# q and k of a windowed attention turned from the loaded tile, two heads on 96 rows instead of 128

### Which function is being tuned?

```python
q = im2cswin(conv2d(q, w_q5, b_q5, pad=2, groups=DIM) + cape)   # (window, head, token, 48)
k = im2cswin(conv2d(k, w_k5, b_k5, pad=2, groups=DIM) + cape)
vw = im2cswin(v)
q = q * SCALE
attn = jnp.einsum('whqd,whkd->whqk', q, k)
attn = jax.nn.softmax(attn, axis=-1)
out = jnp.einsum('whqk,whkd->whqd', attn, vw)
...
x = x + _L0_conv_ref(_gn(x), ...)
x = x + _L1_conv_ref(_gn(x), ...)
```

### Which lines change?

The copy on GpSimd and its packed tile are taken out. TensorE turns 96 columns (a pair of heads, 48 channels each) straight from the loaded tile, which it reads at a step of 16 elements. The turned q and k and their split parts stand on 96 rows. Where ScalarE and VectorE wrote k of a head to that head's own 64 rows, they now work on all 96 rows and multiply by a column of ones and zeros (`own`, loaded once), which also writes the zeros of the other head's rows. TensorE waits for the landing of the loads instead of the copy, and since it now picks the tile by the window's place in its image, its loop body covers the 16 windows of an image instead of 2 windows.

```diff
+    PR = 2 * HD
...
-        qk = [sb(f"c_qk{i}", [P, 2, 2, HEADS * HP]) for i in range(2)]
...
-        q_hi = [sb(f"c_q_hi{i}", [P, 2 * TOKENS], F32R) for i in range(2)]
+        q_hi = [sb(f"c_q_hi{i}", [PR, 2 * TOKENS], F32R) for i in range(2)]
...
-        kz_hi = [sb(f"c_kz_hi{i}", [P, 2, 2, TOKENS], F32R) for i in range(2)]
+        kz_hi = [sb(f"c_kz_hi{i}", [PR, 2, 2, TOKENS], F32R) for i in range(2)]
...
+        own = sb("c_own", [PR, 2])
...
-                        sp.wait_ge(qk_staged, (i - 1) * 16 + (h + 1) * HW)
+                        sp.wait_ge(turned, (i - 1) * 16 + (h + 1) * HW)
...
-            def stage_qk(i, w):
...
-                for s in range(2):
-                    dst = qk[p][:, s, :, :].rearrange("p b (h d) -> p b h d", h=HEADS)[:, :, :, 0:HD]
-                    m = pool.tensor_copy(dst, pair(rqk[h][:, s, :], w % HW))
-                m.then_inc(qk_staged, 1)
...
-            def turn(n, p):
-
-                pe.wait_ge(qk_staged, n + 1)
-                if not (isinstance(n, int) and n == 0):
+            def turn(i, w):
+
+                h, n = w // HW, i * 16 + w
+                if w % HW == 0:
+                    pe.wait_ge(qk_landed[h], i * 32 + 32)
+                if not (isinstance(i, int) and n == 0):
                     pe.wait_ge(turned_lo, n * 3)
                 for s in range(2):
                     for two in range(2):
                         for b in range(2):
-                            m = pe.transpose(ps_t[:, s, two * TOKENS + b * P:two * TOKENS + (b + 1) * P],
-                                             qk[p][:, s, b, two * P:(two + 1) * P], ident[:, :])
+                            heads = view(rqk[h][:, s, :], two * PR * WH + 2 * (w % HW) + b, [[WH, PR]])
+                            m = pe.transpose(ps_t[0:PR, s, two * TOKENS + b * P:two * TOKENS + (b + 1) * P],
+                                             heads, ident[:, :])
                 m.then_inc(turned, 1)
...
-            with pe.Fori(1, (WINDOWS - 2) // 2) as m:
-                n = m * 2
-                window(n, 0, False, 2)
-                window(n + 1, 1, False, 2)
...
+            with pe.Fori(1, IMAGES - 1) as i:
+                for w in range(2 * HW):
+                    window(i, w, False, 2)
...
-                act.activation(kz_hi[p][own(e), :, e, :], ps_t[own(e), 1, :].rearrange("p (a t) -> p a t", a=2),
-                               ACT.Copy).then_inc(turned_hi, 1)
+                act.activation(kz_hi[p][:, :, e, :], ps_t[0:PR, 1, :].rearrange("p (a t) -> p a t", a=2),
+                               ACT.Copy, scale=own[:, e:e + 1]).then_inc(turned_hi, 1)
...
-                dve.wait_ge(turned_hi, n * 3 + (2 + e))
-                dve.tensor_tensor(kz_lo[p][own(e), :, e, :], ps_t[own(e), 1, :].rearrange("p (a t) -> p a t", a=2),
-                                  kz_hi[p][own(e), :, e, :].bitcast(F32), ALU.subtract).then_inc(turned_lo, 1)
+                dve.wait_ge(turned_hi, n * 3 + 3)
+                dve.scalar_tensor_tensor(kz_lo[p][:, :, e, :], ps_t[0:PR, 1, :].rearrange("p (a t) -> p a t", a=2),
+                                         own[:, e:e + 1], kz_hi[p][:, :, e, :].bitcast(F32),
+                                         ALU.mult, ALU.subtract).then_inc(turned_lo, 1)
```

More of the change, by code:

```diff
@@ L712, in attention_phase @@
         x1t = [sb(f"c_x1t{i}", [P, HALF]) for i in range(2)]
-        qk = [sb(f"c_qk{i}", [P, 2, 2, HEADS * HP]) for i in range(2)]
         vs = [sb(f"c_v{i}", [P, 2, HEADS, HP]) for i in range(2)]
-        q_hi = [sb(f"c_q_hi{i}", [P, 2 * TOKENS], F32R) for i in range(2)]
-        q_lo = [sb(f"c_q_lo{i}", [P, 2 * TOKENS], F32R) for i in range(2)]
-        kz_hi = [sb(f"c_kz_hi{i}", [P, 2, 2, TOKENS], F32R) for i in range(2)]
-        kz_lo = [sb(f"c_kz_lo{i}", [P, 2, 2, TOKENS], F32R) for i in range(2)]
+        q_hi = [sb(f"c_q_hi{i}", [PR, 2 * TOKENS], F32R) for i in range(2)]
+        q_lo = [sb(f"c_q_lo{i}", [PR, 2 * TOKENS], F32R) for i in range(2)]
+        kz_hi = [sb(f"c_kz_hi{i}", [PR, 2, 2, TOKENS], F32R) for i in range(2)]
+        kz_lo = [sb(f"c_kz_lo{i}", [PR, 2, 2, TOKENS], F32R) for i in range(2)]
+        own = sb("c_own", [PR, 2])
         prob = sb("c_prob", [P, 4, 2, TOKENS])
@@ L746, in attention_phase @@
         probs_sb = [sem(f"c_probs_sb{i}") for i in range(2)]
-        (id_landed, cleared, qk_staged, v_staged, cx_summed, x1_made, turned, turned_hi, turned_lo, scores,
+        (id_landed, cleared, v_staged, cx_summed, x1_made, turned, turned_hi, turned_lo, scores,
          maxed, expd, probs_turned, pv, out_sb, backed, inverted, scaled, bn_done) = (sem("c_" + n) for n in (
-             "id_landed", "cleared", "qk_staged", "v_staged", "cx_summed", "x1_made", "turned", "turned_hi",
+             "id_landed", "cleared", "v_staged", "cx_summed", "x1_made", "turned", "turned_hi",
              "turned_lo", "scores", "maxed", "expd", "probs_turned", "pv", "out_sb", "backed", "inverted", "scaled", "bn_done"))
         block = ctx.enter_context(nc.Block())
-        def own(e):
-            return slice(HP * e, HP * (e + 1))
         def pair(t, w):
@@ L765, in _ @@
             sp.dma_start(ident[:, :], a["ident"]).then_inc(id_landed, 16)
+            sp.dma_start(own[:, :], a["own"]).then_inc(id_landed, 16)
             def rows(t, i, h):
@@ L807, in _ @@
             for p in range(2):
-                pool.memset(qk[p][:, :, :, :], 0.0).then_inc(cleared, 1)
                 pool.memset(vs[p][:, :, :, :], 1.0).then_inc(cleared, 1)
-                pool.memset(kz_hi[p][:, :, :, :].bitcast(F32), 0.0).then_inc(cleared, 1)
-                pool.memset(kz_lo[p][:, :, :, :].bitcast(F32), 0.0).then_inc(cleared, 1)
                 pool.sem_inc(x1_stored[p], 16)
@@ L814, in _ @@
             pool.sem_inc(x1_made, 2)
-            pool.wait_ge(cleared, 8)
-            def stage_qk(i, w):
[L819 to L824, removed]
-                for s in range(2):
-                    dst = qk[p][:, s, :, :].rearrange("p b (h d) -> p b h d", h=HEADS)[:, :, :, 0:HD]
-                    m = pool.tensor_copy(dst, pair(rqk[h][:, s, :], w % HW))
-                m.then_inc(qk_staged, 1)
+            pool.wait_ge(cleared, 2)
             def stage_v(i, w):
@@ L861, in image @@
                 for w in range(2 * HW):
[L862 to L865, removed]
                     if w + 1 < 2 * HW:
@@ L875, in image @@
                         finish(i - 1, 2 * HW - 1)
-            stage_qk(0, 0)
-            stage_qk(0, 1)
             stage_v(0, 0)
@@ L952, in turn_back, with window @@
                 m.then_inc(backed, 1)
-            def window(n, p, first, ahead):
+            def window(i, w, first, ahead):
+                n, p = i * 16 + w, w % 2
                 for u in range(4):
@@ L966, in window @@
                         if ahead >= 2:
-                            turn(n + 2, p)
+                            turn(*((i, w + 2) if w + 2 < 2 * HW else (i + 1, w + 2 - 2 * HW)))
                     if u == 2:
@@ L971, in window @@
                         turn_back(n, 0)
-            pe.wait_ge(id_landed, 16)
+            pe.wait_ge(id_landed, 32)
             pe.sem_inc(probs_turned, 4)
@@ L976, in _ @@
             turn(0, 0)
-            turn(1, 1)
+            turn(0, 1)
             score(0, 0, 0)
             score(0, 1, 0)
-            window(0, 0, True, 2)
-            window(1, 1, False, 2)
-            with pe.Fori(1, (WINDOWS - 2) // 2) as m:
-                n = m * 2
-                window(n, 0, False, 2)
-                window(n + 1, 1, False, 2)
-            window(WINDOWS - 2, 0, False, 1)
-            window(WINDOWS - 1, 1, False, 0)
+            for w in range(2 * HW):
+                window(0, w, w == 0, 2)
+            with pe.Fori(1, IMAGES - 1) as i:
+                for w in range(2 * HW):
+                    window(i, w, False, 2)
+            for w in range(2 * HW):
+                window(IMAGES - 1, w, False, min(2, 2 * HW - 1 - w))
             weigh(WINDOWS - 1, 1, 1)
@@ L995, in upper_q @@
                 act.wait_ge(turned, n + 1)
-                act.activation(q_hi[p][:, :], ps_t[:, 0, :], ACT.Copy, scale=SCALE).then_inc(turned_hi, 1)
+                act.activation(q_hi[p][:, :], ps_t[0:PR, 0, :], ACT.Copy, scale=SCALE).then_inc(turned_hi, 1)
             def upper_k(n, p, e):
-                act.activation(kz_hi[p][own(e), :, e, :], ps_t[own(e), 1, :].rearrange("p (a t) -> p a t", a=2),
-                               ACT.Copy).then_inc(turned_hi, 1)
+                act.activation(kz_hi[p][:, :, e, :], ps_t[0:PR, 1, :].rearrange("p (a t) -> p a t", a=2),
+                               ACT.Copy, scale=own[:, e:e + 1]).then_inc(turned_hi, 1)
             def take_probs(n, h):
@@ L1021, in exps @@
                                    bias=nmax[:, h, b:b + 1]).then_inc(expd, 1)
+            act.wait_ge(id_landed, 32)
             def window(n, p, ahead, first=False):
@@ L1065, in lower_q @@
```

(11 more changed lines are left out.)

### What did one profiled run look like?

How to read it: one execution, slowest core, us unless ns; L and a number is a source line. 1 busy time by engine, 2 the same in 40 slices (tenths; PEclk the granted TensorE clock), 3 DMA queues, 4 the chain that set the end, 5 groups by cost and what they waited for, 6 DMA issues and landing times. The chain is left out here.

```text
span 14313.4 us, 230556 instructions
## 1 busy us (share of the span) xinstructions
PE 13110.7 (92%) x75776; PEld 10999.4 (77%) x75776; DVE 11895.8 (83%) x14129; ACT 8996.5 (63%) x11182; POOL 4830.0 (34%) x3792
## 2 busy tenths in 40 slices
PE   6888977777777789999999999969999999999999
PEld 5888866566555667777777777749999999999999
DVE  4444478898888978888888888879999999999999
ACT  5888854454444557777777777745555555555555
POOL 1111111111111146666666666633333333333332
PEclk9999999999999999999999999989999999999999
DMA  6999976666656655555555555544444444444443
GB/s 155 239 238 237 241 241 221 235 208 221 238 202 223 224 149 146 135 134 144 145 138 134 142 146 140 134 122 112 125 128 127 125 124 117 127 126 125 128 127 88
DMA packets 2103362, 2329.41 MB, mean 163 GB/s; under 512 B 212737, under 2 KB 1991745, under 8 KB 2044225
## 3 DMA queue, kind: packets, MB, share of 16 engines
q1 hardware_dynamic: 1860354, 1839.83, 43.8%
q0 software_dynamic: 242688, 486.86, 15.9%
HBM read 1507.09 MB, written 817.40 MB: 162 GB/s over the span
## 5 line engine op out<-in xcount | busy, mean ns | idle before, releaser
L77 PE MATMUL e_ps<-e_xh,e_th 128*128 128x480 f32 (+7 forms) x8640 | 2946.2, 341 | 68.4 <-DVE e_xl L1413 68.3
L79 PE MATMUL e_ps<-e_xh,e_tl 128*128 128x480 f32 (+7 forms) x8640 | 2954.9, 342 | 0.0
L78 PE MATMUL e_ps<-e_xl,e_th 128*128 128x480 f32 (+7 forms) x8640 | 2947.8, 341 | 0.0
L77 PE MATMUL b_ps<-b_xh,b_th 128*128 128x512 f32 (+1 forms) x3456 | 1424.6, 412 | 707.5 <-DVE b_xl L647 707.5
L1060 DVE TENSOR_REDUCE c_nmax<-c_ps_s 128x2 f32<-128x512 f32 x2048 | 1407.8, 687 | 759.2 <-PE c_ps_s L915 707.4
L1020 ACT ACTIVATE c_prob<-c_ps_s,c_nmax 128x256 f32<-128x256 f32 x4096 | 1717.1, 472 | 406.8 <-DVE c_nmax L1060 378.8
L77 PEld LDWEIGHTS e_ps<-e_xh,e_th 128*128 128x128 f32 x8640 | 1621.4, 188 | 154.3 <-DVE e_xl L1413 70.1
L1351 POOL TENSOR_TENSOR e_g<-e_t 128x3777 f32<-128x3777 f32 x192 | 1244.9, 6484 | 1433.1 <-DVE e_xl L1413 1404.1
L78 PEld LDWEIGHTS e_ps<-e_xl,e_th 128*128 128x128 f32 x8640 | 1623.7, 188 | 86.9
L79 PEld LDWEIGHTS e_ps<-e_xh,e_tl 128*128 128x128 f32 x8640 | 1622.0, 188 | 80.4
L1383 ACT ACTIVATE e_th<-e_g 128x1920 fp32r<-128x1920 f32 x384 | 1579.5, 4113 | 5.7 <-PE e_ps L79 2.1
(11 more groups left out here) (148 smaller groups left out, 29003.4 us busy)
## 6 DMA issues: line engine op xcount, KB each, us to landing
e_t<-kpad POOLq DMA_DIRECT2D x384, 944.8 KB, 10.5
b_t<-in_w POOLq DMA_DIRECT2D x576, 192.0 KB, 12.8
q<-a_tok SPq DMA_DIRECT2D x64, 1536.0 KB, 17.8
k<-a_tok SPq DMA_DIRECT2D x128, 768.0 KB, 12.5
v<-a_tok SPq DMA_DIRECT2D x64, 1536.0 KB, 15.7
b_raw_v<-v SPq DMA_DIRECT2D x24, 4096.0 KB, 27.2
b_raw_q<-q SPq DMA_DIRECT2D x24, 4096.0 KB, 17.3
b_raw_k<-k SPq DMA_DIRECT2D x24, 4096.0 KB, 29.3
```

The costliest lines, as they stand in the source:

```text
L77: pe.matmul(out, w_hi, x_hi, start=start, stop=False)
L78: pe.matmul(out, w_hi, x_lo, start=False, stop=False)
L79: return pe.matmul(out, w_lo, x_hi, start=False, stop=stop)
```

### How fast was the old version?

| what | value |
|---|---|
| median of 3 runs (lowest to highest) | 14324.24 us (14321.1 to 14330.78) |
| the profiled execution's own time | 14315.08 us |
| its span | 14313.4 us |
| mean granted TensorE clock | 0.982 |
| TensorE matmul, busy over the span | 13110.7 us (92%) |
| VectorE | 11895.8 us (83%) |
| ScalarE | 8996.5 us (63%) |
| GpSimd | 4830.0 us (34%) |
| attention, first to last transpose of q and k (start times) | 5126.7 to 9489.9 us |

### What happened to the run time?

New time over old: 1.0065, so slower.

The changed kernel took 14,412.65 us (median; 14,403.35 to 14,424.43), the kernel before 14,322.67 us beside it. The ratio is 1.0065 with an interval of 1.0047 to 1.0082, so it is slower by some 90 us. The profiled execution has a span of 14,412.7 us at a mean granted clock of 0.977 (0.982 before).

What follows compares the result with a forecast made beforehand. The prediction took TensorE to bound the attention, with the turn on its path. Its sum was 14,324 - 100 (fewer columns) + 35 (longer loop), about 14,260 us, with a range of 14,190 to 14,580 us.

Steps and rivals of the forecast that it cites:

- TensorE sets the pace of the attention: In the attention, TensorE was taken as the bound: busy 991.62 us of a sampled millisecond, VectorE 820.83, GpSimd 606.51.
- The turn's pitch follows the columns loaded, so 96 for 128 saves 100 us: In the turn's eight transposes on TensorE, 0.105 us each: 0.2 us saved a window, about 100 us over 512 windows.
- The long loop gives back at most 40 us: TensorE's attention loop over 16 windows instead of 2: issue idle of at most 40 us over 30 images, 35 in the sum.
- VectorE's new form costs the same, 681 ns for 684: VectorE's lower part of k: the three-operand form takes 681 ns against 684, so no change in time.
- If it ends slower, it is because of the reading at a step of 16: TensorE's loads at half speed: 0.42 us a window, about 14,570 us; nearly as likely as the gain, slower given 0.40.
- The copies that leave GpSimd are worth nothing by themselves: Two GpSimd copies in the attention, 1.7 us a window, release nothing late; removing them alone should be worth nothing.

### Why the prediction went the wrong way

The forecast was a gain, 14,260 us: 100 us less for transposes of 96 columns and 35 more for the longer loop. The kernel took 14,412.65 us, a loss of 90.

The main cause of the loss is the loop of 16 windows on TensorE. With that loop alone put into the kernel before, the attention grew by 74.0 us, where the whole change made it grow by 90.2; with the short loop put back into the changed kernel (the transposes then read one resident tile) it shrank by 67.3 us. At each of the 29 image boundaries looked at, TensorE sat idle for 3.5 us (102.8 us in all) with nothing to wait for but instructions, 311 more packets came on the queue that fetches them, and in the changed kernel the clock then fell to 1.2 GHz for a while. A body of 4 windows, at 14 packets against 11, had neither repeated fetches nor stalls; a body of 32 halved the stalls while the fetched bytes stayed nearly the same. So the stall belongs to a jump back whose target is no longer held; that is inferred from the packets and the stalls coming and going together. That the added packets are TensorE's is inferred from their coming and going with its loop. The Trainium skill, page "Runtime: NRT & Kernel Launch", section "Instruction fetch mechanics", has this rule: a taken branch whose target lies outside the window that is held waits until the target's page has been fetched. The rows agree, 3.5 us at each jump. The same section of the Trainium skill gives TensorE an instruction memory of 128 KiB (131 KB), but calls the held window two pages, which at its 16 KiB a page are 33 KB. The rows do not decide between these sizes. With 4 windows in the body, 6 windows of code more (ahead of, in and behind the loop) came with 3 packets more of 16.4 KB each; with 16 windows, 506 windows more fetched in all came with 311. That is an estimate of 8 to 10 KB a window, 131 to 161 KB for the 16 windows that stalled and 33 to 40 KB for the 4 that did not.

How the prediction's steps fared:

- *TensorE sets the pace of the attention.* It held in the main: a 3.88 us stall of TensorE gave VectorE a wait of 4.38 us. It was not TensorE alone, since shorter operations of ScalarE and VectorE also shortened the attention (below).
- *The turn's pitch follows the columns loaded, so 96 for 128 saves 100 us.* This step failed. The stretch from a turn to the next score was 0.85 us before and 0.87 after (means over all turns 0.82 and 0.84). With the 96 columns read densely each load took 126 ns where one of 128 columns took 141, yet from the first of eight loads to the next score's load it was 0.82 us in both. The columns loaded are not what sets the pitch; what does was not tried.
- *The long loop gives back at most 40 us.* This term was mis-sized: by itself the loop made the attention 74.0 us longer, where the sum had 35. With the saving above, which did not come, it turned the sign. It was taken from VectorE's own loop over an image, 1.4 us a jump (1.2 over a longer stretch, 36.0 us in 29 jumps). TensorE's jump took 3.5 us, and across a boundary a window grew from 9.88 to 14.10 us, 4.2 x 29 = 122 us; shorter windows inside an image gave some of it back. With the loop alone in the kernel before, the boundaries at which the clock stayed up took about 11.9 us and the others 13.9, so the fall of the clock, which the forecast left out, is about half of what a boundary with it loses.
- *VectorE's new form costs the same, 681 ns for 684.* This failed too. The row it was read from multiplies by a constant; with a column of 96 values the same form took 738 ns, and ScalarE's copy went from 588 to 681. Without the column (plain copy and subtraction, the zeros left out) the changed kernel's attention was 37.7 us shorter. Of that, 10.5 us show as TensorE's shorter waits for the lower parts of k (24.9 us with the column, 14.4 without); the way of the rest, and how it divides between the two engines, is not shown. The Trainium skill, page "ScalarE: Activation LUTs", section "What ACT_TABLE_LOAD costs", puts about 93 ns on each such operand of ScalarE; the rows agree, 681 ns with the column and 590 without on the same 96 rows.
- *If it ends slower, it is because of the reading at a step of 16.* The forecast held this nearly as likely as the gain, at 0.42 us a window. The outcome was slower but not for that reason in the main: reading densely in place of the step moved the attention by 1.2 us of 4,453.5, though a load took 162 ns with the step and 126 without. Inside an image the dense windows were 0.03 us shorter, an estimate of 12 to 14 us in all, which the longer boundaries on that run's chip seem to have hidden. That the measured time lies within the range is luck: its upper end came from this reading at half the speed. The Trainium skill, page "SBUF — State Buffer", section "Door 1: The DMA port swizzle", has a penalty for each access that crosses to a new 16-byte line. The load agrees, 162 ns for 126; of eight loads' 0.29 us a window, 0.03 reach the window's time, so the pitch hides nearly all of it.
- *The copies that leave GpSimd are worth nothing by themselves.* This stays open. Loop and column together make 74.0 + 37.7 = 111.7 us, so all the rest of the change (no copies, 96 rows, k written over all rows) comes to 90.2 - 111.7 = -21.5 us, if the parts add up. By the changed kernel with the short loop, 22.9 us above the kernel before, it is 22.9 - 37.7 = -14.8 us. None of these was run alone.

### What carries over to other kernels?

A loop body that is unrolled to pick a buffer by a static index has a price that depends on its length: compare the packets on the instruction queue before and after, and look for issue idle at the jump. On the engine that sets the pace a short body that is not fetched again was better here (4 windows: ratio 0.9988 to the kernel with 2; 16 windows: 1.0052). And the price of an operation is read from a row with the same kinds of operands: a constant and a column are two different forms.

### What did the runs show of the hardware?

- TensorE's stall at the jump back of a long loop body was 3.2 to 3.9 us with 16 windows in the body and 3.4 to 4.0 with 32, more than twice the 1.2 us of VectorE at its own loop's jump; with 2 or 4 windows there was none.
- After those stalls the granted clock fell from 2.4 to 1.2 GHz at all 29 boundaries of the changed kernel; with the loop alone in the kernel before it stayed up at 6 of 28, with nearly the same stalls (3.25 to 3.47 us, the others 3.31 to 3.79). What decides was not tried.
- A jump back without a stall seems cheap but not free: in the kernel before, windows inside an image took 8.449, 8.402 and 8.382 us with 2, 4 and 16 windows in TensorE's loop body.
- fp32 weight loads for a transpose took 141 ns for 128 columns, 126 for 96 and 162 for 96 at a step of 16 elements, all at a pitch of 0.10 to 0.11 us; a column of values in place of a constant took VectorE's three-operand form from 676 to 738 ns.
